# Queries and keys of grouped-query scores kept in float32, with the calls of every engine in another order

**Profiler page.** One profiled execution on the slowest core, in us unless ns is written; L12 is line 12 of the kernel. 1 busy time (PEld: TensorE's weight loads), 2 busy tenths in 40 slices (PEclk: granted clock), 3 DMA queues, 4 the chain that ended last, 5 costly groups with the idle time before them and its releaser, 6 DMA issues.

```text
span 238.6 us, 5343 instructions; the slowest of 8 cores (232.8 to 238.6 us)
## 1 busy us (share of the span) xinstructions
PE 202.7 (85%) x1912; PEld 154.2 (65%) x1912; DVE 195.3 (82%) x398; ACT 159.5 (67%) x440; POOL 87.8 (37%) x110
## 2 busy tenths in 40 slices
PE   0659999999799997887688879989889997999970
PEld 0523878788678975775336744656667886699950
DVE  2545989692897888779879899999989999978993
ACT  5366837896999896378377868899977674333220
POOL 6515100303035436101179484783770102122240
PEclk9999999999999999999799997999999999999997
DMA  6999999629880020036134025747266564000000
GB/s 101 266 212 332 343 361 313 241 28 305 294 277 31 0 67 4 0 117 239 31 125 154 4 58 121 192 108 185 47 141 158 133 100 88 3 4 0 25 0 23
DMA packets 25562, 31.22 MB, mean 131 GB/s; under 512 B 17984, under 2 KB 18752, under 8 KB 25408
## 3 DMA queue, kind: packets, MB, share of 16 engines
q1 hardware_dynamic: 25536, 30.88, 45.7%
HBM read 26.42 MB, written 0.26 MB: 112 GB/s over the span
## 4 chain that ended last, share of the span: by engine, by line
DVE 24%; PE 19%; POOL 18%; issue 17%; DMA 13%; ACT 6%; SPq 2%; DVEq 0%; POOLq 0%; ACTq 0%
DMA staging_ring<-in_piece 7%; DMA rows<-in_rows 5%; PE ps L76 4%; PE ps L78 4%; PE ps L77 4%; DVE x_residual L1741 4%; DVE oss_weights_then_experts L274 4%; POOL work L1384 3%; POOL work L1381 3%; DVE gqa_weights L274 3%; POOL keys_and_tables L1393 3%; DVE ffn_weights_then_probs L1481 2%; POOL retention_then_experts L936 2%; POOL small L292 2%; PE ps L679 1%
## 5 line engine op out<-in xcount | busy, mean ns | idle before, releaser
L76 PE MATMUL ps<-xT_parts,oss_weights_then_experts 128*128 128x128 f16 x184 | 31.8, 219 | 1.5 <-DVE work L512 1.5
L77 PE MATMUL ps<-xT_parts,oss_weights_then_experts 128*128 128x128 f16 x184 | 31.7, 219 | 0.0
L78 PE MATMUL ps<-xT_parts,oss_weights_then_experts 128*128 128x128 f16 x184 | 31.7, 219 | 0.0
L274 DVE SCALAR_TENSOR_TENSOR oss_weights_then_experts<-staging_ring,oss_weights_then_experts 128x768 f16<-128x768 f32 (+1 forms) x23 | 28.4, 1255 | 3.1 <-ACT oss_weights_then_experts L263 3.1
L1706 POOL TENSOR_TENSOR retention_then_experts<-gqa_weights,retention_then_experts 128x512 f16<-128x512 f32 (+1 forms) x10 | 10.5, 1051 | 36.8 <-ACT retention_then_experts L1700 36.8
L263 ACT ACTIVATE oss_weights_then_experts<-staging_ring 128x768 f16<-128x768 f32 (+1 forms) x23 | 20.3, 923 | 3.8 <-DMA staging_ring<-in_piece 3.8
L632 POOL TENSOR_TENSOR work<-work,small 128x512 f32<-128x512 f32 x8 | 10.0, 1248 | 33.7 <-DVE small L627 33.7
L539 PE MATMUL ps<-gqa_weights,ctxT_raw 128*128 128x512 f32 x32 | 17.6, 688 | 3.0 <-DMA gqa_weights<-in_piece 3.0
L76 PEld LDWEIGHTS ps<-xT_parts,oss_weights_then_experts 128*128 128x128 f16 x184 | 18.0, 98 | 3.1 <-DVE work L512 2.9
L292 POOL TENSOR_TENSOR small<-small,neghalf 128x1 f32<-128x1 f32 x12 | 7.8, 646 | 31.2 <-DVE small L287 31.2
L77 PEld LDWEIGHTS ps<-xT_parts,oss_weights_then_experts 128*128 128x128 f16 x184 | 18.0, 98 | 0.8 <-issue 0.3
(11 more groups left out here) (260 smaller groups left out, 690.0 us busy)
## 6 DMA issues: line engine op xcount, KB each, us to landing
staging_ring<-in_piece SPq DMA_DIRECT2D x22, 512.0 KB, 8.6
staging_ring<-in_piece SPq DMA_DIRECT2D x17, 384.0 KB, 3.5
gqa_weights<-in_piece SPq DMA_DIRECT2D x8, 512.0 KB, 8.5
oss_weights_then_experts<-in_piece SPq DMA_DIRECT2D x4, 512.0 KB, 12.8
gqa_weights<-in_ret_weights SPq DMA_DIRECT2D x1, 1024.0 KB, 19.7
x_residual<-in_x SPq DMA_DIRECT2D x2, 128.0 KB, 3.0
ctxT_raw<-in_piece SPq DMA_DIRECT2D x1, 256.0 KB, 5.8
out<-x_residual SPq DMA_DIRECT2D x2, 128.0 KB, 1.7
```

The source lines that it names most:

```text
L76: nc.tensor.matmul(out, a[0], b[0], start=start, stop=False, skip_group_check=True)
L77: nc.tensor.matmul(out, a[0], b[1], start=False, stop=False, skip_group_check=True)
L78: return nc.tensor.matmul(out, a[1], b[0], start=False, stop=stop, skip_group_check=True)
L274: self.nc.vector.scalar_tensor_tensor(out=self.parts[i][1], in0=self.slot(i), scalar=WS if i != CTX else 1.0, in1=self.parts[i][0], op0=AL ...
```

**Starting point.**

| | before |
|---|---|
| median of 2 runs | 242.86 us (242.0 to 243.73) |
| the profiled execution | 240.33 us |
| its span, slowest core | 238.6 us (232.8 to 238.6 over the cores) |
| TensorE (PE) busy | 202.7 us, 85% |
| VectorE (DVE) busy | 195.3 us, 82% |
| ScalarE (ACT) busy | 159.5 us, 67% |
| GpSimd (POOL) busy | 87.8 us, 37% |
| mean granted TensorE clock, by core | 0.978 to 0.991 |

**Task.**

```python
x = x + gated_recurrence(layernorm(x))                 # layer 0
x = x + cross_attention(layernorm(x), ctx)             # 16 heads of 128
x = x + fp8_gelu_ffn(layernorm(x))
x = x + retention(layernorm(x))                        # layer 1, 16 heads of 16
x = x + grouped_query_attention(layernorm(x), ctx)     # below
x = x + mixture_of_experts(layernorm(x))               # 16 experts, top 4, and a shared one

# grouped_query_attention: 16 query heads, 4 key heads, head size 128
q, k, v = x @ wq, x @ wk, x @ wv
k_ctx, v_ctx = ctx @ wk_ctx, ctx @ wv_ctx
q, k, k_ctx = rms_norm(q) * q_norm_w, rms_norm(k) * k_norm_w, rms_norm(k_ctx) * k_norm_w
q, k = q * cos + rotate_half(q) * sin, k * cos + rotate_half(k) * sin
scores = q @ concat(k_ctx, k).T / sqrt(128) + causal_mask   # 128 rows, 256 keys, for each head
out = softmax(scores) @ concat(v_ctx, v)
return out @ wo
```

**Modification.** The transposed queries `qT` and keys `kT` are held as one float32 tile in place of a pair of float16 tiles. ScalarE still copies them out of PSUM with the same scale; `dve_keys` and `dve_queries`, the subtractions of VectorE, are gone, and whoever waited for them waits for ScalarE's copy. A score is one float32 matmul in place of three float16 ones, and the mask is added as before. The semaphores of the halves become one each.

```diff
--- before.py
+++ after.py
@@ -1134,7 +1134,7 @@
         self.s_eye, self.s_tab = sem("gqa_masks"), sem("gqa_tables")
         self.s_q, self.s_sq = (sem("gqa_q" + t) for t in ("", "_squares"))
         self.s_turned, self.s_qvar, self.s_rope, self.s_qrms = (sem("gqa_q_" + t) for t in ("turned", "var", "rotated", "rms"))
-        self.s_qT, self.s_qhi, self.s_qlo = sem("gqa_qT"), sem("gqa_q_hi"), sem("gqa_q_lo")
+        self.s_qT, self.s_qread = sem("gqa_qT"), sem("gqa_q_read")
         self.s_s, self.s_max, self.s_exp = (sem("gqa_" + t) for t in ("scores", "max", "exp"))
         self.s_rinv = sem("gqa_reciprocal")
         self.s_phi, self.s_plo = (sem("gqa_probs_" + t) for t in ("hi", "lo"))
@@ -1142,15 +1142,15 @@
         self.s_c, self.s_cread, self.s_o = (sem("gqa_mixed" + t) for t in ("", "_read", "_projected"))
         self.s_kv, self.s_kvar, self.s_ksq = sem("gqa_kv"), sem("gqa_k_var"), sem("gqa_k_mean_squares")
         self.s_kturned, self.s_krope, self.s_krms = (sem("gqa_k_" + t) for t in ("turned", "rotated", "rms"))
-        self.s_kn, self.s_kT, self.s_khi, self.s_klo = (sem("gqa_k" + t) for t in ("_normed", "T", "_hi", "_lo"))
+        self.s_kn, self.s_kT, self.s_kread = (sem("gqa_k" + t) for t in ("_normed", "T", "_read"))
         self.s_vhi, self.s_v = sem("gqa_values_hi"), sem("gqa_values")
         kv, w, late = Bump(c.kv), Bump(c.work), Bump(c.late)
         self.kT, self.v = [], []
         for _ in SEQ:
-            self.kT.append(kv.pair([P, KVH, KEYS]))
+            self.kT.append(kv.take([P, KVH, KEYS], F32))
             self.v.append(kv.pair([P, 2, KVN]))
         self.probs = [kv.take([P, REP, KEYS], F32) for _ in range(2)]
-        first, self.qT, self.mix = kv.pair([P, 2 * REP, S]), kv.pair([P, W1]), kv.take([P, W1], F32)
+        first, self.qT, self.mix = kv.pair([P, 2 * REP, S]), kv.take([P, W1], F32), kv.take([P, W1], F32)
         self.halves = Bump(c.ffn_home).pair([P, REP, KEYS])
         self.turn, self.swap = ([w.take([P, REP, HD], F32) for _ in range(2)] for _ in range(2))
         self.squares = w.take([P, REP, HD], F32)
@@ -1227,7 +1227,7 @@
 
     def wait_keys(self, engine, b, own):
 
-        engine.wait_ge(self.s_klo, 2 * own + b + 1)
+        engine.wait_ge(self.s_kread, 2 * own + b + 1)
 
     def pe_job(self, pe, n, cross, ffn):
         c = self.c
@@ -1324,20 +1324,15 @@
             ins = self.c.nc.tensor.transpose(self.c.bank(self.KEY_BANKS[j])[:, i * S:(i + 1) * S], self.key(j)[:, i, :], self.c.ident[:, :])
         ins.then_inc(self.s_kT, 1)
 
-    def key_place(self, n, part):
+    def key_place(self, n):
         b, own = self.JOBS[n][0:2]
-        return self.kT[b][part][:, :, own * S:(own + 1) * S]
+        return self.kT[b][:, :, own * S:(own + 1) * S]
 
     def act_keys(self, act, n, cross):
         j = n // 2
         act.wait_ge(cross.s_c, cross.PARTS)
         act.wait_ge(self.s_kT, j + 1)
-        self.c.nc.scalar.activation(self.key_place(n, 0), self.per_head(self.KEY_BANKS[j]), ACT.Copy, scale=1.0 / WS).then_inc(self.s_khi, 1)
-
-    def dve_keys(self, dve, n):
-        j = n // 2
-        dve.wait_ge(self.s_khi, j + 1)
-        self.low(self.key_place(n, 1), self.per_head(self.KEY_BANKS[j]), self.key_place(n, 0), 1.0 / WS, self.s_klo)
+        self.c.nc.scalar.activation(self.key_place(n), self.per_head(self.KEY_BANKS[j]), ACT.Copy, scale=1.0 / WS).then_inc(self.s_kread, 1)
 
 
 
@@ -1395,7 +1390,7 @@
     def pe_transpose_queries(self, pe, u, ffn):
         pe.wait_ge(self.s_rope, 2 * u + 2)
         if u:
-            pe.wait_ge(self.s_qlo, u)
+            pe.wait_ge(self.s_qread, u)
         else:
             pe.wait_ge(ffn.s_gside, B * ffn.UNITS)
         for i in range(REP):
@@ -1406,17 +1401,13 @@
         act.wait_ge(self.s_qT, u + 1)
         if u:
             act.wait_ge(self.s_s, 2 * u)
-        self.c.nc.scalar.activation(self.qT[0], self.c.bank(self.T_BANK), ACT.Copy, scale=HD ** -0.5 / WS).then_inc(self.s_qhi, 1)
-
-    def dve_queries(self, dve, u):
-        dve.wait_ge(self.s_qhi, u + 1)
-        self.low(self.qT[1], self.c.bank(self.T_BANK), self.qT[0], HD ** -0.5 / WS, self.s_qlo)
+        self.c.nc.scalar.activation(self.qT, self.c.bank(self.T_BANK), ACT.Copy, scale=HD ** -0.5 / WS).then_inc(self.s_qread, 1)
 
 
 
     def pe_scores(self, pe, u):
         b, g = divmod(u, KVH)
-        pe.wait_ge(self.s_qlo, u + 1)
+        pe.wait_ge(self.s_qread, u + 1)
         self.wait_keys(pe, b, 1)
         self.wait_values(pe, b, 1)
         pe.wait_ge(self.s_eye, 4)
@@ -1426,8 +1417,8 @@
             for j in range(2):
                 i = 2 * f + j
                 at = self.c.bank(self.S_BANK + f)[:, j * KEYS:(j + 1) * KEYS]
-                split_product(self.c.nc, at, [p[:, i * S:(i + 1) * S] for p in self.qT], [p[:, g, :] for p in self.kT[b]],
-                              j == 0, False)
+                self.c.nc.tensor.matmul(at, self.qT[:, i * S:(i + 1) * S], self.kT[b][:, g, :], start=j == 0, stop=False,
+                                        skip_group_check=True)
                 ins = self.c.nc.tensor.matmul(at[:, S:KEYS], self.eye, self.mask, start=False, stop=True, skip_group_check=True)
             ins.then_inc(self.s_s, 1)
```

Besides, the calls of all five lists stand in another order: the loads of SyncE, and the calls of GpSimd, TensorE, ScalarE and VectorE. No other call is added or left out. The part of TensorE's list that holds the first half of the grouped-query stage:

```diff
         gqa.pe_queries(pe, 0, ffn)
         gqa.pe_job(pe, 4, cross, ffn)
         gqa.pe_job(pe, 5, cross, ffn)
+        gqa.pe_queries(pe, 1, ffn)
+        ffn.pe_out(pe, 1, 0)
+        gqa.pe_transpose_queries(pe, 0, ffn)
+        ffn.pe_out(pe, 1, 1)
+        gqa.pe_queries(pe, 2, ffn)
+        gqa.pe_keys(pe, 4)
         ret.pe_x(pe, 1)
-        gqa.pe_queries(pe, 1, ffn)
+        gqa.pe_scores(pe, 0)
         ret.pe_values(pe, 1, ffn)
         ret.pe_project(pe, 1, 0)
         ret.pe_project(pe, 1, 1)
-        gqa.pe_transpose_queries(pe, 0, ffn)
+        gqa.pe_transpose_queries(pe, 1, ffn)
         ret.pe_scores(pe, 1, 0)
-        gqa.pe_keys(pe, 4)
-        gqa.pe_queries(pe, 2, ffn)
+        gqa.pe_queries(pe, 3, ffn)
         ret.pe_scores(pe, 1, 1)
-        gqa.pe_scores(pe, 0)
-        gqa.pe_transpose_queries(pe, 1, ffn)
+        gqa.pe_scores(pe, 1)
         ret.pe_mix(pe, 1)
+        gqa.pe_transpose_queries(pe, 2, ffn)
         ret.pe_sums(pe, 1)
         ret.pe_out(pe, 1)
-        gqa.pe_queries(pe, 3, ffn)
-        gqa.pe_scores(pe, 1)
+        gqa.pe_mix(pe, 0)
+        gqa.pe_scores(pe, 2)
         gqa.pe_x(pe, 1)
-        gqa.pe_transpose_queries(pe, 2, ffn)
+        gqa.pe_transpose_queries(pe, 3, ffn)
         gqa.pe_job(pe, 6, cross, ffn)
         gqa.pe_queries(pe, 4, ffn)
-        gqa.pe_scores(pe, 2)
-        gqa.pe_transpose_queries(pe, 3, ffn)
         gqa.pe_job(pe, 7, cross, ffn)
-        gqa.pe_mix(pe, 0)
+        gqa.pe_scores(pe, 3)
         gqa.pe_queries(pe, 5, ffn)
-        gqa.pe_scores(pe, 3)
         gqa.pe_project(pe, 0, ffn)
-        gqa.pe_transpose_queries(pe, 4, ffn)
         gqa.pe_keys(pe, 6)
         gqa.pe_mix(pe, 1)
         gqa.pe_queries(pe, 6, ffn)
+        gqa.pe_transpose_queries(pe, 4, ffn)
+        gqa.pe_project(pe, 1, ffn)
         gqa.pe_scores(pe, 4)
         gqa.pe_transpose_queries(pe, 5, ffn)
+        gqa.pe_queries(pe, 7, ffn)
         gqa.pe_mix(pe, 2)
-        gqa.pe_project(pe, 1, ffn)
         gqa.pe_scores(pe, 5)
         gqa.pe_project(pe, 2, ffn)
-        gqa.pe_queries(pe, 7, ffn)
         gqa.pe_mix(pe, 3)
         gqa.pe_transpose_queries(pe, 6, ffn)
         gqa.pe_project(pe, 3, ffn)
...
```

and the same stretch of VectorE's list:

```diff
+        gqa.dve_rotate(dve, 0)
+        gqa.dve_key(dve, 4)
         ffn.dve_activation(dve, 1, 1)
-        c.norm_apply(dve, 0, 4)
         ffn.dve_gated(dve, 1, 1)
-        gqa.dve_x(dve, 0)
-        c.lo(dve, MOE + 1)
+        gqa.dve_rotate(dve, 1)
         ffn.dve_add(dve, 1)
         c.norm_stats(dve, 1, 3, 1.0 + F32_EPS, F32_EPS * EPS)
-        gqa.dve_rotate(dve, 0)
+        gqa.dve_value(dve, 5)
         c.norm_apply(dve, 1, 3)
-        c.lo(dve, MOE + 2)
         ret.dve_x(dve, 1)
-        gqa.dve_key(dve, 4)
-        c.lo(dve, MOE + 3)
-        gqa.dve_value(dve, 5)
-        ret.dve_qk(dve, 1)
-        gqa.dve_rotate(dve, 1)
-        ret.dve_mask(dve, 1, 0)
-        gqa.dve_queries(dve, 0)
-        gqa.dve_keys(dve, 4)
-        ret.dve_mask(dve, 1, 1)
         gqa.dve_max(dve, 0)
         gqa.dve_rotate(dve, 2)
+        ret.dve_qk(dve, 1)
+        gqa.dve_reciprocal(dve, 0)
+        ret.dve_mask(dve, 1, 0)
+        gqa.dve_probs_lo(dve, 0)
+        ret.dve_mask(dve, 1, 1)
+        gqa.dve_rotate(dve, 3)
+        c.lo(dve, MOE + 3)
         ret.dve_weighted(dve, 1)
         ret.dve_mean_squares(dve, 1)
-        gqa.dve_queries(dve, 1)
-        gqa.dve_reciprocal(dve, 0)
+        gqa.dve_max(dve, 1)
         ret.dve_add(dve, 1)
         c.norm_stats(dve, 1, 4)
-        gqa.dve_probs_lo(dve, 0)
+        gqa.dve_reciprocal(dve, 1)
         c.norm_apply(dve, 1, 4)
-        gqa.dve_max(dve, 1)
+        gqa.dve_max(dve, 2)
         gqa.dve_x(dve, 1)
-        gqa.dve_rotate(dve, 3)
-        gqa.dve_queries(dve, 2)
```

(19 more changed lines are left out.)

**Forecast.** VectorE was taken to set the pace, busy 56.3 of 60 us from 110 to 170 us. 3.6 us of relief plus 1.5 us of clock less 0.3 us of scores: 4.8 us off 242.9 us, 238 us, 80% within 230 to 244 us.

**After the run.** Faster: a run takes 1.5% less time than it did.

| | before | changed kernel |
|---|---|---|
| median of all runs on this chip | 240.90 us (10 runs) | 237.86 us (11 runs) |
| ratio of the undisturbed runs | | 0.9846, 95% interval 0.9805 to 0.9887 |
| the profiled execution | 240.33 us | 237.1 us |
| its span, over the cores | 232.8 to 238.6 us | 231.9 to 235.4 us |

By the ratio the changed kernel takes 1.5% less, 3.7 us of 240.9; the medians lie 3.0 us apart. In some runs, three of the eleven of the changed kernel here, the cores of one die or of both run at a lower clock and the time comes to about 250 us; the ratio leaves such runs out, the medians of the table do not. The measured 237.9 us lie beside the 238 us forecast and inside its range.

The account below looks back on a forecast made before the run.

Parts of the forecast that it names:

- the larger chance, 0.47: Whole kernel: faster by over 2%, chance 0.47.
- the case that had 0.44: Whole kernel: time within 2% of the kernel before, chance 0.44.
- VectorE's relief, 3.6 us: VectorE, 110 to 170 us: half of its 7.1 us counted, 3.6 us, since its neighbours then wait for GpSimd and attention.
- the 7.1 us taken from VectorE: VectorE: twelve float16 remainders removed, eight of queries and four of keys, 12 x 0.59 = about 7.1 us.
- the queries: Grouped-query attention: each query remainder also stood between ScalarE's copy and the scores; no separate size given.
- The price of float32 scores, 3.4 us: TensorE's scores: 0.43 us per float32 product against 0.33 us per head, 32 x 0.10 = 3.4 us more.
- has room: TensorE, 110 to 170 us: busy only 51.2 of 60 us, so the longer scores fall where it has room.
- 0.3 us of the price: Longer scores on the path: 0.3 us subtracted from the gain.
- The clock, 1.5 us: TensorE's clock: if even pauses avoid half of the 3.6 us loss, about 1.5 us may reach the end.
- The prediction's 3.6 us: TensorE, 110 to 170 us: a clock of 0.91 over 40 us stands for 3.6 us of full-speed time.
- the way to the other side: TensorE: new pauses and longer scores, half clock for 10 us, about 5 us beyond the relief, 248 us; slower: chance 0.09.

Follow-up runs that it names:

- the order alone: New order of all five lists against the kernel before, float16 halves kept, VectorE's twelve remainder calls put back: 242.59 us, ratio 0.9982.
- the order alone and two calls moved: New order with float16 halves and twelve calls put back, remainders of the first two context keys moved up, against the kernel before: 239.79 us, ratio 0.9913.

**Why the prediction was right in its total and wrong in its parts.**

**The main cause.** By the time of the slowest core the order of the calls brings most of the gain. With the new order and float16 halves, VectorE's twelve subtractions put back and the two that free a PSUM bank placed early, the kernel took 0.991 of the time before (0.987 to 0.996); the whole change took 0.988 (0.981 to 0.995) on the same chip. Float32 operands alone, in the old order, took 1.0095 (1.005 to 1.014), slower. In the new order they gain, and on most cores more than the order does: the median core takes 233.6 us with them and 236.0 us without, against 237.6 us before. The slowest core shows only 0.3% of that, which the intervals don't separate from zero. The order's own gain is made early: the norm of sequence 0 ahead of the feed-forward network ends at 70.6 to 72.4 us in all new-order traces, not at 77.0 us.

**Direction and total: right, the closeness in part luck.** 238 us forecast, 237.9 us measured. The forecast took 4.8 us off the 242.9 us of the first two runs; the ratio of 0.985 is 3.7 us off 240.9 us. The same sum from 240.9 us would have given 236.1 us, so the starting value, 2 us too high, made up for a gain put too high, and the terms below were off in both directions. A gain of over 2% had been given the larger chance, 0.47; what came, 1.5%, is the case that had 0.44.

**VectorE's relief, 3.6 us: wrong.** The step was that half of the 7.1 us taken from VectorE reaches the end, because VectorE was busy 56.3 of 60 us. With only that done, the time rose by 1%. The 37.7 us in which VectorE had been fullest (from sequence 1's norm before the attention to sequence 0's before the experts) stayed 37.7 us. Behind them a subtraction by GpSimd took 3.5 us and not 1.2 us, as it now came behind a call of VectorE that it had been ahead of, and ran beside three of them; TensorE waited 2.0 to 2.1 us for it on all eight cores, four of them ran at half clock behind that wait, and VectorE stood up to 4.5 us waiting for TensorE. A busy share of 94% had shown that VectorE had no slack, but each engine works off a written list, and calls that vanish from one list shift the others against each other. In the new list that load does matter: with twelve calls of equal size put back, which no score waited for, the kernel took 242.3 us and not 238.7 us on that chip. Without them and with float32 scores the gain is the 2.4 us of the median core above.

**Which of the twelve calls mattered: missed.** The prediction singled out the queries, whose remainders stand between copy and scores. The put-back calls cost the slowest core 3.6 us and the median core 4.6 us, and 3.2 us of this are the waits that two of them caused at the context keys: TensorE waited 1.34 and 1.87 us for VectorE to have read PSUM bank 5, before it could start the next projection there. Better placed, with float16 halves, they left 0.41 us of such waits and one new wait of 1.2 us behind VectorE, and the stretch that holds them, from sequence 0's norm before the feed-forward network to the one before the attention, went from 40.2 to 38.3 us (36.8 us with float32). So a good part of what float32 seemed to save on top of the order (0.998 against 0.989 for the whole change) was the place of two calls.

**The price of float32 scores, 3.4 us: too small.** The term was 0.43 us for a float32 product against 0.33 us, times 32 heads, which is 3.2 us and not 3.4 us. In the new kernel a product takes 0.49 us before its mask starts, so TensorE gets 32 x (0.49 - 0.33) = 5.1 us more. I had taken the distance from a run of eight like instructions; here a bf16 one stands between two products. TensorE "has room" fits the 37.7 us just named, which hold 20 of the 32 scores and didn't grow in the old order; but VectorE's relief falls there too, so the two aren't told apart. Only 0.3 us of the price had gone into the sum. What of the 5.1 us reaches the end was not isolated; between the two sequences' norms before the experts the whole change takes 30.5 us and the order alone 29.5 us.

**The clock, 1.5 us: seen rightly, its worth not shown.** The prediction's 3.6 us were lost time, from two stretches of half clock of 3.4 us each on the slowest core (its case to the other side sets 10 us of half clock against them, which would lose 5 us). The 3.4 us pause at 112 us did cause the first: filled with spare matmuls, it left all eight cores at full clock there, and that stretch became 1.5 us shorter. But the time didn't fall (1.003, from 1.000 to 1.006); a later stretch became 1.1 us longer, with a wait of ScalarE for a transposing DMA of 3.0 to 3.3 us on every core. For the order as a whole, on the chip where all three ran, the median core lost 5.0 us of clock before (span times one less the mean clock; part of this lies at the very end, some 2 us), 3.1 us with the order alone and two calls moved, 2.3 us with the whole change, and took 237.6, 236.0 and 233.6 us (medians over all cores of all runs). Nine readings of the kernel before lost under 3.4 us, and their median is 236.9 us, still 3.3 us above the changed kernel's 233.6. So the clock is a part of the gain, not the whole; a figure for it was argued here, not isolated.

**Why the time fell less than the median core.** On that chip the median core fell by 4.0 us, from 237.6 to 233.6 us, the slowest of eight only from 239.7 to 237.2 us (medians over the runs), because the whole change has a weak place of its own. This is in small what the prediction named as the way to the other side: TensorE pauses where it did not, and half clock comes back. In one execution cores without a half clock around 140 us took 232.2 and 232.5 us, and one that waited 2.38 us there for a DMA and then ran at half clock took 238.2 us. With VectorE's twelve calls in the new order this wait was never over 0.7 us.

**What stays open.** Which of the moved calls bring the 4 us that the new order is ahead at sequence 0's first norm after the recurrence, at 26 us and not at 30 us. Four of them, put alone into the old order, brought that norm to 29.1 us only and made the kernel 3.2% slower; its trace shows TensorE waiting 5.6 us while one of them, a GpSimd call, ran ahead of work on the path. With the new order 23 remainders of staged weights take VectorE 24.0 us and not 28.9 us, as at most 10 of 184 such calls on eight cores still run beside GpSimd, against 100; what of this reaches the end is not shown either.

**To carry to other kernels.**

Where engines work off written lists, a call that is taken away can be worth nothing, or cost 1% as here, until the lists are written anew, and an order can't be judged with the old calls put back just anywhere: measure both, and look in the trace at where each put-back call makes another engine wait. Ask of every reader of a PSUM bank who wants the bank next; the wait stands in front of that matmul, not behind the reader's result. With a metric of the slowest core, read the cores apart, since one pause that most cores don't have can set the time and hide a gain that the others show. Lay the versions side by side at marks that all of them have, such as the norm calls here: that tells in which stretch a reordering gains, where single waits do not.

**Not expected of the hardware.**

- A third level of TensorE's clock. On one chip the records show 0.81 in stretches of dense matmuls between 20 and 92 us, with the new order and float16 halves for a whole window of core 4:

```profile
69.00:84.00 15.00, 14.88 (x156) 13.75 (x154) 11.26 (x25) 12.81 (x35) 5.35 (x7) 0.81 0.61 193
```

  No stretch of that level stands in the traces of this kernel and its variants from the other chips. The Trainium skill, "TensorE: Matmul & The Clock Gate", Seeing it yourself, says that a peak-current limiter takes a die to 13/16 of the clock once three of its cores run dense matmuls; 13/16 is 0.8125, and the trace agrees in the level, but not in that a whole die is taken: in the execution with the 3.4 us pause filled by spare matmuls cores 4 and 5 show such stretches from 47 to 63 and 72 to 87 us, and cores 6 and 7 of the same die none.
- The same pause of 3.40 us was followed by half clock on seven cores and not on the eighth.
- How much VectorE and GpSimd hold each other up. VectorE's call on 128x512 float32, 0.69 us after the change, took 1.72 us before, while GpSimd's 3.99 us operation ran beside it. A start 0.5 us earlier or later can decide which of the two pays. In the kernel before GpSimd's subtraction for the experts near 190 us starts 0.3 to 0.5 us ahead of a remainder on VectorE, on all eight cores: it takes 1.16 us, the remainder 1.4 to 1.7 us. With float32 operands in the old order the remainder starts 0.2 to 0.3 us ahead, on all eight cores: it takes 0.95 us, and GpSimd's call 3.4 to 3.5 us, which is 1 us beyond the end of the third remainder in a row. The 128x512 call, before and then after:

```profile
19.79 1.72 DVE L440 SCALAR_TENSOR_TENSOR work<-work 128x512 f32<-128x512 f32 x1
```

```profile
12.72 0.69 DVE L440 SCALAR_TENSOR_TENSOR work<-work 128x512 f32<-128x512 f32 x1
```
